# Mixture-of-experts stage: down weights kept in SBUF, only gate and up weights streamed, and the work at both ends of the tile loop reordered

### Which function is being tuned?

```python
x = x + _L0_xattn_ref(_layernorm(x, axis=-1), ctx_2048, ctx_2048)
x = x + _L0_ffn_ref(_layernorm(x, axis=-1), ...)   # 16 experts, 4 per token
x = x + _L1_xattn_ref(_layernorm(x, axis=-1), ctx_2048)
x = x + _L1_ffn_ref(_layernorm(x, axis=-1), ...)   # the dense layer, 704 wide
...
def _L0_ffn_ref(hidden_states, router_weight, router_bias, gate_up_proj, gate_up_proj_bias, down_proj, down_proj_bias):
    x = hidden_states.reshape(-1, hdim)
    logits = x @ router_weight.T + router_bias
    top_val, top_idx = jax.lax.top_k(logits, TOP_K)            # TOP_K = 4, E = 16
    top_val = jax.nn.softmax(top_val, axis=-1)
    router_scores = jnp.zeros_like(logits).at[jnp.arange(T)[:, None], top_idx].set(top_val)
    gate_up = jnp.einsum('th,ehd->etd', x, gate_up_proj) + gate_up_proj_bias[:, None, :]
    gate, up = gate_up[..., ::2], gate_up[..., 1::2]
    gate = jnp.minimum(gate, LIMIT)
    up = jnp.clip(up, -LIMIT, LIMIT)
    glu = gate * jax.nn.sigmoid(gate * ALPHA)
    out = jnp.einsum('etd,edh->eth', (up + 1.0) * glu, down_proj) + down_proj_bias[:, None, :]
    out = out * router_scores.T[:, :, None]
    return out.sum(axis=0)
```

### What does the change do?

- The gate and up part (512 KB per tile) is streamed; the down weights of all 16 experts are loaded once, in two transfers ahead of the routing, and TensorE picks its expert by a register that it reads from SBUF for each tile. Tile 0's gate and up weights are loaded ahead too, since tile 0 is always expert 0's. A buffer comes free after gate and up of its tile.
- The one-hot rows of all 32 pairs per partition are kept (they were 24, reused), and the softmax scores, their transposition, the bias of the down product and the slot scores move from before the tiles and their first steps to later steps.
- The dense layer's down weights are loaded and split into high and low parts inside the tile loop (step 38), and no longer after it.
- The 16 evictions of transposed keys after the loop are shared by ScalarE and VectorE. Batch 0 is combined token half by token half, and the normalisation and the quantising of batches 0 and 1 are interleaved.

The diff, cut to its core (left out: new addresses in SBUF, PSUM bank numbers, a semaphore that is merged with another):

```diff
@@ -571,6 +571,12 @@
 
+        def K_tr_dve(dve, n):
+            dve.wait_ge(s_kc, 1)
+            o = take(dve, ("K", "t", n))
+            empty(dve.tensor_scalar(K_chunk(n), o[:, :].rearrange("p (h d) -> p h d", d=P), g_kc[:, 2:3], g_kc[:, 3:4],
+                                    ALU.mult, ALU.add), ("K", "t", n))
+
 
...
@@ -593,20 +599,23 @@
         b_lgT = arena[:, 22016:23040]
-        b_ea = arena[:, 10240:10240 + NTP * NE].rearrange("p (j e) -> p j e", e=NE)
+        b_ea = arena[:, 14336:14336 + NTP * NE].rearrange("p (j e) -> p j e", e=NE)
         b_4e = [y[:, 4 + 2 * n:6 + 2 * n, :].rearrange("p a d -> p (a d)").rearrange("p (t k e) -> p t k e", k=TOPK, e=NE)
...
         b_idx, b_et = b_reg3.take([NTP]).bitcast(I32), b_reg3.take([NTP]).bitcast(I32)
+        b_at = arena[:, 27200:27200 + NTP].bitcast(I32)
         b_dst, b_sc = b_reg3.take([NTP]).bitcast(I32), b_reg3.take([T, TOPK])
...
         NW = 6
-        b_w = [arena[:, W_EXP * n:W_EXP * n + W_EXP] for n in range(NW)]
+        W_GU, W_DN, DN_AT = 2 * KD * D, KD * D, 6144
+        b_w = [arena[:, W_GU * n:W_GU * n + W_GU] for n in range(NW)]
+        b_dw = arena[:, DN_AT:DN_AT + NE * W_DN].rearrange("p (e w) -> p e w", w=W_DN)
         b_xT = [b_reg4.take([KD, P]) for _ in range(2)]
...
@@ -652,20 +662,27 @@
         def B_sp(sp):
+            sp.dma_start(b_w[0], ew_d[0][:, 0:W_GU]).then_inc(s_bw[0], 16)
+            for e in (0, NE // 2):
+                sp.dma_start(b_dw[:, e:e + NE // 2, :], ew_d[e:e + NE // 2, :, W_GU:W_EXP].rearrange("e p w -> p e w"))\
+                    .then_inc(s_bdw, 16)
             sp.wait_ge(s_bet, 1)
-            for j in range(NTL):
+            for j in range(1, NTL):
+                if j == 3:
+                    sp.wait_ge(s_bxg[0], 16)
                 if j >= NW:
-                    take(sp, ("B", "dn", j - NW))
+                    take(sp, ("B", "gu", j - NW))
                 e = sp.value_load(b_et[0:1, j:j + 1], min_val=0, max_val=NE - 1)
-                sp.dma_start(b_w[j % NW], ew_d[bass.ds(e, 1), :, :].rearrange("o p w -> (o p) w")).then_inc(s_bw[j % NW], 16)
-                if j == NW - 1:
+                sp.dma_start(b_w[j % NW], ew_d[bass.ds(e, 1), :, 0:W_GU].rearrange("o p w -> (o p) w"))\
+                    .then_inc(s_bw[j % NW], 16)
+                if j == NW + 3:
                     D_first_sp(sp)
...
                              b_pairs_d[TOPK * P * t:TOPK * P * (t + 1), :].rearrange("(p k) d -> p k d", k=TOPK))\
-                    .then_inc(s_bk[t // 2], 16)
+                    .then_inc(s_bk[t // 2] if t else s_bk0, 16)
 
...
@@ -712,10 +729,8 @@
                         n = TOPK * t + k
-                        m = pe.matmul(o[:, 0:NTP], b_oneB[:, n % 24, :], b_oneA[:, n, :], start=(n == 0),
+                        m = pe.matmul(o[:, 0:NTP], b_oneB[:, n, :], b_oneA[:, n, :], start=(n == 0),
                                       stop=(n == T * TOPK - 1))
-                    if t < T - 1:
-                        m.then_inc(s_btu, 1)
                 if t == T - 1:
...
@@ -752,8 +767,6 @@
                 K_raw_pe(pe, n)
-            route()
-            K_raw_pe(pe, 14)
 
...
@@ -775,29 +788,33 @@
                 o = claim(pe, ("B", "dn", j))
+                at_ = pe.value_load(b_at[0:1, j:j + 1], min_val=DN_AT, max_val=DN_AT + (NE - 1) * W_DN)
                 pe.wait_ge(s_bh, j + 1)
                 for k in range(KD):
-                    c0 = 1024 + D * k
-                    m = pe.matmul(o[:, 0:D], b_hT[j % 2][:, k, :], b_w[j % NW][:, c0:c0 + D],
+                    m = pe.matmul(o[:, 0:D], b_hT[j % 2][:, k, :], arena[:, bass.ds(at_ + D * k, D)],
                                   start=(k == 0), stop=(k == KD - 1))
...
             rows_T(0)
-            K_raw_pe(pe, NK - 1)
+            pe.wait_ge(s_bdw, 32)
             for s_ in range(NTL + 2):
...
                 if s_ in (0, 1):
-                    down_bias(2 * s_)
-                    down_bias(2 * s_ + 1)
+                    K_raw_pe(pe, NK - 2 + s_)
+                if s_ == 2:
+                    route()
+                if s_ in (4, 5):
+                    down_bias(2 * s_ - 8)
+                    down_bias(2 * s_ - 7)
                 if s_ >= 2:
...
 
-        s_btu = sem("b_one_hots_used")
+        s_bdw = sem("b_down_weights_loaded")
         s_boa, s_bot = sem("b_tile_one_hots"), sem("b_places_in_tiles")
...
@@ -846,18 +863,21 @@
             rows_T(0)
-            K_raw_act(act, NK - 1)
             for s_ in range(NTL + 2):
...
                     gelu(s_)
+                if s_ in (0, 1):
+                    K_raw_act(act, NK - 2 + s_)
                 if s_ >= 2:
...
                     D_split_act(act, D_STEPS[s_])
+                if s_ == D_DOWN_STEP:
+                    D_down_act(act)
             B_diagonals_act(act, 1)
-            for n in range(NK):
+            for n in range(0, NK, 2):
                 K_tr_act(act, n)
...
@@ -877,8 +897,8 @@
                     .then_inc(s_bxg[j % NR], 16)
-                if 3 <= j < 6:
-                    K_rstd_pool(pool, C, j - 2)
+                if 6 <= j < 9:
+                    K_rstd_pool(pool, C, j - 5)
                 if j - 5 in D_STEPS:
...
@@ -918,13 +938,16 @@
 
-        def B_combine_dve(dve, V, b):
-            dve.wait_ge(s_bk[b], 32)
-            for k in range(TOPK):
-                for t in (2 * b, 2 * b + 1):
+        def B_combine_dve(dve, V):
+            for t in range(2):
+                if t == 0:
+                    dve.wait_ge(s_bk0, 16)
+                else:
+                    dve.wait_ge(s_bk[0], 16)
+                for k in range(TOPK):
                     V.do(dve.scalar_tensor_tensor(out=x[:, t, :], in0=b_back[:, TOPK * t + k, :],
                                                   scalar=b_sc[:, t, k:k + 1], in1=x[:, t, :], op0=ALU.mult, op1=ALU.add))
-                V.sync()
+                    V.sync()
 
...
@@ -1027,6 +1048,7 @@
             V.do(dve.tensor_copy(b_et, b_ef))
+            V.do(dve.tensor_scalar(b_at, b_ef, float(W_DN), float(DN_AT), ALU.mult, ALU.add))
             V.sync()
...
@@ -1058,11 +1080,10 @@
             mask_dve(dve, V)
-            dve.wait_ge(s_bc, 16)
+            dve.wait_ge(s_small, 64)
             V.do(dve.tensor_scalar(b_sp, const("iota")[:, 0:NTP], float(P), const("spare"), ALU.mult, ALU.add))
...
             experts_dve(dve, V)
-            scores_dve(dve, V)
             o = take(dve, ("B", "table"))
...
@@ -1073,10 +1094,7 @@
             tile_bias_dve(dve, V)
-            dve.wait_ge(s_byst, 16 * B)
-            for c in range(2):
-                o = take(dve, ("B", "sT", c))
-                empty(dve.tensor_copy(b_sT[0:NE, c * 512:c * 512 + 512], o[0:NE, :]), ("B", "sT", c))
+            scores_dve(dve, V)
 
...
@@ -1099,24 +1117,33 @@
                 gate_up(j)
-                if j == 0:
+                if j == 2:
                     slot_scores_dve(dve, V)
-                if j in (1, 2):
-                    for c in (2 * j - 2, 2 * j - 1):
+                if j == 3:
+                    dve.wait_ge(s_byst, 16 * B)
+                    for c in range(2):
+                        o = take(dve, ("B", "sT", c))
+                        empty(dve.tensor_copy(b_sT[0:NE, c * 512:c * 512 + 512], o[0:NE, :]), ("B", "sT", c))
+                if j in (5, 6):
+                    for c in (2 * j - 10, 2 * j - 9):
                         o = take(dve, ("B", "bd", c))
...
                         empty(dve.tensor_tensor(xb, xb, o[:, :], ALU.add), ("B", "bd", c))
-                    for c in (2 * j - 2, 2 * j - 1):
+                    for c in (2 * j - 10, 2 * j - 9):
                         have(dve, ("B", "bd", c))
-                if j == 6:
+                if j == 4:
                     G_consts_dve(dve, V)
-                if 4 <= j < 4 + NK:
-                    K_norm_dve(dve, j - 4)
-                if j == 7:
+                if 7 <= j < 7 + NK:
+                    K_norm_dve(dve, j - 7)
+                if j == 8:
                     ctx_scale_dve(dve, V)
-                if 8 <= j < 32:
-                    ctx_quant_dve(dve, V, j - 8)
+                if 12 <= j < 36:
+                    ctx_quant_dve(dve, V, j - 12)
                 hidden(j)
+                if j == D_DOWN_STEP + 1:
+                    D_down_dve(dve)
+            for n in range(1, NK, 2):
+                K_tr_dve(dve, n)
 
...
@@ -1131,6 +1158,7 @@
         D_FIRST, D_EVERY = 10, 5
+        D_DOWN_STEP = 38
         D_STEPS = {D_FIRST + D_EVERY * n: n for n in range(NI)}
...
@@ -1232,9 +1260,6 @@
             sp.dma_start(d_uw, uwT_d).then_inc(s_dw, 16)
-
-        def D_sp(sp):
-            take(sp, ("B", "dn", NTL - 1))
             sp.dma_start(d_dw[:, 0:NI - 1, :], dwT_d[0:(NI - 1) * P, :].rearrange("(i p) d -> p i d", p=P))\
...
@@ -3093,7 +3118,6 @@
                 B_diagonals_act(act, b)
-            D_down_act(act)
             for b in LOW:
...
```

(41 more changed lines are left out.)

### Where does the old version spend its time?

The page is one execution under the profiler, slowest core; times in us unless marked ns, Lnnn a source line. Parts: engine busy times, 40 slices in busy tenths (PEclk is TensorE's granted clock), DMA queues, the critical chain, the costliest instruction groups (busy, mean ns, idle before and its releaser), DMA issues. The chain is left out here.

```text
span 993.9 us, 18319 instructions
## 1 busy us (share of the span) xinstructions
PE 908.2 (91%) x6108; PEld 771.2 (78%) x6108; DVE 764.4 (77%) x2125; ACT 570.5 (57%) x1664; POOL 499.7 (50%) x409
## 2 busy tenths in 40 slices
PE   8989988888889988996889999999999999999978
PEld 7458877686768755663678899988999889999966
DVE  6646875444785778999889889798887898788785
ACT  1742333236534778774664866746766667766743
POOL 3255787662123223434575565565664745645650
PEclk9989999999999989997999999999999999999999
DMA  6156988885201100000010000201001010000201
GB/s 211 44 208 213 349 306 291 281 303 207 93 1 61 70 17 2 2 22 0 22 64 2 22 22 2 65 1 43 2 1 65 1 43 2 1 23 1 97 1 43
DMA packets 24093, 79.57 MB, mean 80 GB/s; under 512 B 3744, under 2 KB 9968, under 8 KB 23488
## 3 DMA queue, kind: packets, MB, share of 16 engines
q1 hardware_dynamic: 18400, 65.03, 18.9%
q0 software_dynamic: 4512, 12.33, 3.3%
q10 hardware_dynamic: 1088, 1.05, 0.3%
HBM read 70.13 MB, written 8.26 MB: 79 GB/s over the span
## 5 line engine op out<-in xcount | busy, mean ns | idle before, releaser
L2498 ACT ACTIVATE y<-bank,g_mx 128x256 f32<-128x256 f32 x256 | 117.5, 486 | 115.5 <-DVE g_mx L2681 115.5
L2782 POOL TENSOR_TENSOR y<-y,g_sm 128x1024 f32<-128x1024 f32 x64 | 120.0, 1895 | 25.3 <-DVE g_sm L2697 25.3
L2758 POOL TENSOR_TENSOR g_c<-arena 128x1024 fp32r<-128x1024 f32 x30 | 64.0, 2132 | 112.4 <-DVE arena L2602 112.4
L2371 PE MATMUL bank<-arena 128*128 128x256 f32 x512 | 116.3, 380 | 0.0
L2371 PEld LDWEIGHTS bank<-arena 128*128 128x128 f32 x512 | 94.9, 190 | 12.0 <-issue 0.2
L772 PE MATMUL bank<-arena 128*128 128x128 f32 x752 | 93.9, 277 | 1.4 <-issue 1.2
L772 PEld LDWEIGHTS bank<-arena 128*128 128x128 f32 x752 | 89.2, 194 | 2.4 <-issue 2.3
L2254 PE MATMUL bank<-cst,y 128*128 128x128 f32 x512 | 71.9, 274 | 11.0 <-POOL y L2782 6.3
L1084 DVE TENSOR_SCALAR arena<-bank,arena 128x128 f32<-128x128 f32 x94 | 28.5, 345 | 68.2 <-PE bank L772 35.0
L2681 DVE TENSOR_REDUCE g_mx<-bank 128x2 f32<-128x512 f32 x128 | 79.2, 676 | 0.2 <-PE bank L2371 0.2
L2348 PE MATMUL bank<-g_qh,g_xs 128*128 128x256 f32 x256 | 66.8, 298 | 7.0 <-POOL g_xs L2732 6.8
(11 more groups left out here) (422 smaller groups left out, 2598.1 us busy)
## 6 DMA issues: line engine op xcount, KB each, us to landing
arena<-in_dram SPq DMA_DIRECT2D x47, 768.0 KB
arena<-in_dram SPq DMA_DIRECT2D x21, 512.0 KB, 3.3
arena<-b_pairs SPq DMA_DIRECT2D x8, 512.0 KB, 7.4
arena<-in_dram SPq DMA_DIRECT2D x3, 1024.0 KB, 4.9
arena<-in_dram SPq DMA_DIRECT2D x2, 704.0 KB
x<-in_dram SPq DMA_DIRECT2D x4, 256.0 KB, 5.5
cx<-in_dram SPq DMA_DIRECT2D x4, 256.0 KB, 5.6
cxT<-in_dram SPq DMA_DIRECT2D x4, 256.0 KB, 5.9
```

The lines of the kernel that those rows point to most:

```text
L2371: m = pe.matmul(o[:, st * 256:st * 256 + 256], g_t[:, c, st * P:st * P + P], keys, start=True, stop=True)
L2498: m = act.activation(g_p[:, c, st, :], o[:, st * 256:st * 256 + 256], ACT.Exp, bias=g_mx[j % 2][:, 2 * c + st:2 * c + st + 1], accum_out=g ...
L2758: pool.tensor_tensor(cat, g_o[j % 2], g_om, ALU.subtract).then_inc(s_gc, 1)
L2782: pool.tensor_tensor(pf, pf, sums, ALU.mult).then_inc(s_gp, 1)
```

### How long did it take before?

| | |
|---|---|
| time, median of 3 runs | 997.43 us |
| profiled execution, its own time | 995.69 us |
| its span | 993.9 us |
| granted TensorE clock, mean | 0.987 |
| TensorE busy (matmul) | 908.2 us (91%) |
| VectorE busy | 764.4 us (77%) |
| ScalarE busy | 570.5 us (57%) |
| GpSimd busy | 499.7 us (50%) |
| expert loads | 47 of 768 KB |
| expert weights and pairs | from 59 us to 260 us of the span |

### What happened to the run time?

Run time went up by 0.72%.

| | before | after |
|---|---|---|
| time, median of 12 runs | 995.47 us | 1,003.65 us |
| range of the runs | 991.09 to 997.9 | 998.25 to 1,005.2 |
| profiled span | 993.9 us | 1,001.2 us |
| mean granted clock | 0.987 | 0.979 |
| DMA traffic, whole kernel | 79.57 MB | 71.46 MB |

The kernel became slower: the ratio of the times is 1.0072, with a 95% interval of 1.0052 to 1.0093. This ratio is worked out over all runs and so differs a little from the quotient of the two medians, 1.0082.

The account below looks back on a forecast made before the run. The prediction took the tile loop before to be bound by DMA, with TensorE pacing it after the change. Its terms, 18 + 7 - 12 + 6 = 19 us less, gave 978 us, with 964 to 991 us as the range.

Parts of the forecast that it names:

- The tile loop is bound by DMA, so a third less weight traffic takes 18 us off it.: Tile loop: with less streamed, TensorE paces all 45 steps at 2.89 us, 135 us with moved work, 18 us less.
- The third step of the loop starts 7 us earlier.: Loop start: weights no longer compete with the first gather, and slot scores and biases move behind; about 7 us earlier.
- Five microseconds of moved work: Tile loop: some 5 us of bias and score work moved into it, counted within its 135 us.
- The register that TensorE reads for each tile's down weights costs 12 us.: Tile loop: a read takes an estimated 0.5 us, half of it exposed, 47 times 0.25, or 12 us lost.
- Sharing the evictions of the transposed keys between ScalarE and VectorE takes 6 us off the chain behind the loop.: Behind the loop: evictions of keys fall from 12.12 to about 6 us, so the chain moves up some 6 us.
- a register read that drains TensorE's queue: Tile loop: 0.9 us exposed per tile, 42 us against 31 gained, giving 1,008 us; 7% for slower by over 0.3%.

### Why was the prediction wrong?

It said 978 us, 19 us less. Measured were 8 us more, 1,003.65 against 995.47. The sum had four terms.

**The tile loop is bound by DMA, so a third less weight traffic takes 18 us off it.** This step failed, and it is the largest miss. The queues' share of 0.91 was taken for the limit, but it only says that they were kept busy: in the kernel before, the loads of weights waited 62.1 us for buffers that TensorE had yet to free, and no listed wait of TensorE in the steady stretch was for weights. The loop with the smaller loads took 132.5 us from tile 8 to tile 46, against 130.6 before. With 41 of its 47 gate and up loads left out, and a share of only 0.21, it took 131.1 us. With the gathers and scatters of rows left out and the weights still streamed, it took 109.1 us, TensorE's own pace of 2.87 us a tile; the last two are one execution each. So the pace is lost to stalls that go with GpSimd's indirect row transfers, which the change leaves as they were.

**The third step of the loop starts 7 us earlier.** Right as far as it goes: the transposition of tile 3 came at 74.03 us and not at 83.52. But the bias and score products that had stood ahead of it now stand between tiles 3 and 8, which took 23.1 us and not 14.4, with a wait for VectorE and a stretch of low clock, and tile 8 came at 97.16 us against 97.93. Five microseconds of moved work had been allowed for; 8.7 were paid, and nothing of the head start was left.

**The register that TensorE reads for each tile's down weights costs 12 us.** It costs nothing that can be measured: with a fixed address the kernel's ratio to before was 1.0081 (1.0056 to 1.0107), with the reads 1.0072 (1.0052 to 1.0093). These are two chips, and some 2 to 3 us would stay unseen, but not 12. A read takes 0.30 us in the trace and runs beside the gate and up products ahead of it. The estimate was taken from SyncE's reads and issues together, and half of it was called exposed without a row that shows it.

**Sharing the evictions of the transposed keys between ScalarE and VectorE takes 6 us off the chain behind the loop.** This has the wrong sign and is the main cause of the slower kernel. Two evictions took 1.63 us at best and not 1.52, since TensorE fills a bank only when it was emptied and there are two of them: a second engine to empty them found no work waiting. And VectorE's program has its eight evictions ahead of batch 0's combination, which began at 254.59 us and not at 244.80, though the pairs had been asked for at 241.3 us and no wait for them shows. The chain from the combination through normalising, quantising and transposing to the dense layer was given no place in the sum. In the kernel before it was close behind: TensorE's sums, which follow the evictions, and filler products behind them held the first transposition until 262.20 us, and batch 0's rows were ready at 258.3 us. So the prediction was right that the evictions led there, but only by some 4 us, and with the sharing it is the rows that come last.

With the evictions alone put back on ScalarE the kernel took 997.17 us, 1.0013 of before (0.9989 to 1.0036); with the sharing alone put into the kernel before, it took 1,002.32 us, 1.0072 of before (1.0034 to 1.0110), which is as much as the whole loss. The stretch from the loop's end to the dense layer gives the same split in every trace: 39.8 us before, 39.7 and 38.7 us in the two kernels with the evictions on ScalarE, and 43.6 to 46.3 us in the five with shared ones. How much of it is the order on VectorE and how much the slower evictions, no run separates in the changed kernel: its sums started 15.9 us after the loop's end, against 13.8 before and 14.2 with the sharing alone.

The way to a slower kernel that the prediction named, a register read that drains TensorE's queue, was not the one that happened. The clock takes part in the loss, and its share was not separated. The mean granted clock over the runs was 0.979 in the changed kernel, 0.981 with the evictions back on ScalarE and 0.984 before, and of the changed kernel's runs the four longest had 0.972 to 0.977 and the three shortest 0.979 to 0.985. It is not the cause by itself: with the sharing alone in the kernel before it was 0.982, and the loss was as large.

### What carries over to other kernels?

Before work is handed to a second engine, look at what stands behind it in that engine's order: an instruction that waits for a matmul holds up everything behind it in the program, as the last eviction held the combination until 254.59 us. Before an eviction is shared, look whether the evicting engine is what TensorE waits for in the long run, or the alternation of filling and emptying over too few banks.

A high DMA share shows that transfers are under way, not that anyone waits for them. What a step waits for, summed over the loop, tells more, and so does one kernel that leaves the traffic out.

### What did the runs show of the hardware?

From tile 8 on, 9 to 11 tiles of the 38 take over 3.6 us in each of the seven traces with row transfers, and none in the one without. In the longest of these stalls the results of TensorE seem to reach the other engines late. One of the changed kernel, in its timeline:

```profile
171.74 0.38 PE L775 MATMUL bank<-cst,kv_more 128*128 128x128 f32 x2
...
171.96 1.95 PE L785 MATMUL bank<-arena 128*128 128x128 f32 x16
...
174.01 0.97 POOL L897 DMA_INDIRECT kv_more<-b_rows,arena  x1 [0.30 <-issue]
...
175.29 0.98 POOL L891 DMA_INDIRECT b_pairs<-arena  x1 [0.31 <-issue]
176.22 0.37 ACT L853 COPY arena<-bank 128x256 f32<-128x256 f32 x1 [1.87 <-remote]
176.65 0.44 PE L775 MATMUL bank<-cst,kv_more 128*128 128x128 f32 x2 [1.87 <-issue]
...
179.15 0.61 DVE L1102 TENSOR_SCALAR arena<-bank,arena 128x128 f32<-128x128 f32 x2 [4.65 <-remote]
```

The transposition of 171.74 us should be done by 172.1; ScalarE, idle from 174.35, copies it at 176.22. The gate and up products end by the trace at 173.9; VectorE, idle from 174.50, takes them at 179.15. The profile names no releaser for either ("remote"). Five to seven such waits of VectorE come in each loop, in the kernel before as in those after, and with the DMA share at 0.21; without the row transfers there was none. In "Perfetto Trace Analysis", section "Summary: the profiler window per engine type", the Trainium skill says that the end of a TensorE instruction in the profile is an estimate. These rows fit that, and so it stays open whether the matmuls ended late or their signals came late.

Other waits name a transfer of rows. TensorE waited for a gather in the changed kernel:

```profile
158.40 0.41 PE L775 MATMUL bank<-cst,kv_more 128*128 128x128 f32 x2 [3.42 <-DMA kv_more<-b_rows,arena]
```

In the kernel before, between 100 and 229 us, ScalarE waited 11.2 us, in eight waits, for a scatter that frees its buffer. And GpSimd has little room to catch up. A transfer holds it for 0.97 us or more, and the next starts 0.30 us behind it, so the two of a tile take at least 2.5 of the 2.87 us. At every fifth step, six times, it also splits dense weights, mostly for 1.4 to 1.6 us, and may wait for ScalarE first, as it did for 2.32 us at 165.70 us. That GpSimd's full schedule makes the stalls is a rival to late signals. It was not tested, by moving the splits away or by leaving out the gathers and the scatters one at a time, and so why the row transfers slow the loop stays open.
